# Attention and quantised layer: a second, feature-major copy of the input in place of token turns on TensorE

**Profile.** One profiled execution on the slowest core, in us unless ns is written; L12 is line 12 of the kernel. 1 busy time (PEld: TensorE's weight loads), 2 busy tenths in 40 slices (PEclk: granted clock), 3 DMA queues, 4 the chain that ended last, 5 costly groups with the idle time before them and its releaser, 6 DMA issues.

```text
span 3209.4 us, 70497 instructions
## 1 busy us (share of the span) xinstructions
PE 3005.5 (94%) x26296; PEld 2656.3 (83%) x26368; DVE 2294.1 (71%) x4397; ACT 1666.1 (52%) x3021; POOL 1018.8 (32%) x1580
## 2 busy tenths in 40 slices
...
DMA packets 117440, 158.00 MB, mean 49 GB/s; under 512 B 9280, under 2 KB 74816, under 8 KB 112448
## 3 DMA queue, kind: packets, MB, share of 16 engines
...
## 4 chain that ended last, share of the span: by engine, by line
issue 71%; POOL 28%; POOLq 1%; SPq 0%; DMA 0%; DVE 0%; ACT 0%
POOL PR L456 6%; POOL ZB L464 5%; POOL RSTD L436 4%; POOL XR L452 4%; POOL ZB L465 4%; POOL NMR L437 1%; POOL RSTD L434 1%; POOL NMR L435 1%; POOLq L152 1%; POOL ML L447 0%; POOL MH L446 0%; SPq L320 0%; SPq L317 0%; DMA VBIAS<-in_L_attn_bqkv_dram 0%; DVE RAMAX L915 0%
## 5 line engine op out<-in xcount | busy, mean ns | idle before, releaser
L304 POOL TENSOR_TENSOR TINY<-HALF 128x1 f32<-128x1 f32 x8 | 1.5, 193 | 1348.0 <-PE SBANK L583 1348.0
L456 POOL TENSOR_TENSOR PR<-PR,SM 128x1024 f32<-128x1024 f32 x128 | 242.7, 1907 | 292.9 <-DVE SM L1071 292.9
L947 DVE SCALAR_TENSOR_TENSOR KT<-WORK,BIAS,KT 64x512 fp32r<-64x512 f32 x256 | 192.0, 750 | 170.8 <-ACT KT L752 168.2
L473 PE MATMUL SBANK<-XH,WQH 128*128 128x256 f32 x1024 | 298.0, 291 | 0.0
L473 PE MATMUL WORK<-WSH,XH 128*128 128x256 f32 x1024 | 297.1, 290 | 0.4 <-issue 0.3
L474 PE MATMUL WORK<-WSL,XH 128*128 128x256 f32 x1024 | 292.0, 285 | 0.0
L475 PE MATMUL WORK<-WSH,XL 128*128 128x256 f32 x1024 | 291.7, 285 | 0.0
L475 PE MATMUL SBANK<-XH,WQL 128*128 128x256 f32 x1024 | 289.4, 283 | 0.0
L474 PE MATMUL SBANK<-XL,WQH 128*128 128x256 f32 x1024 | 289.3, 282 | 0.0
L464 POOL TENSOR_TENSOR ZB<-ZB,RSC 128x512 f32<-128x512 f32 x128 | 165.5, 1293 | 382.0 <-ACT ZB L884 381.5
L752 ACT ACTIVATE KT<-WORK,BIAS 64x512 fp32r<-64x512 f32 x256 | 174.9, 683 | 201.4 <-PE WORK L475 198.0
...
## 6 DMA issues: line engine op xcount, KB each, us to landing
XRAW<-_attn_hidden_states_dram SPq DMA_DIRECT2D x128, 256.0 KB, 4.6
XR<-_attn_hidden_states_dram SPq DMA_DIRECT2D x128, 256.0 KB, 2.7
out_dram<-ZB SPq DMA_DIRECT2D x128, 256.0 KB, 2.1
...
```

The costliest lines, as they stand in the source:

```text
L456: nc.gpsimd.tensor_tensor(pr, pr, SM[:, s, :].rearrange("p (h a) -> p h a", a=1).to_broadcast([P, HEADS, LM]), ALU.mult).then_inc(b_norm, 1)
L473: nc.tensor.matmul(out_ap, lh, rh, start=start, stop=False)
L947: ins = nc.vector.scalar_tensor_tensor(KT[other, q, toks], w[r, :], BIAS[r, G + g:G + g + 1], KT[r, q, toks].bitcast(F32), ALU.add, sub)
```

**Old kernel.**

| what | value |
|---|---|
| median of 3 runs | 3209.69 us (3204.02 to 3212.77) |
| profiled execution, its own time | 3211.17 us |
| its span in the profile | 3209.4 us |
| TensorE (PE) busy | 3005.5 us, 94% |
| VectorE (DVE) busy | 2294.1 us, 71% |
| ScalarE (ACT) busy | 1666.1 us, 52% |
| GpSimd (POOL) busy | 1018.8 us, 32% |
| first turn of tokens starts | 48.2 us |
| first key product (WORK<-XH,WKH) starts | 73.2 us |
| 48 to 73 us: PE, DVE, ACT, POOL busy | 17.81, 19.13, 9.20, 0.00 us |
| granted TensorE clock, mean | 0.987 of full speed |

**Computes.**

```python
qkv = x @ Wqkv + bqkv                      # q, k, v: (8, 16, 2048, 32); q *= 1/sqrt(32)
q_l, k_l = q, k averaged over 32 tokens    # 64 landmarks
attn1 = softmax(q @ k_l.T); attn2 = softmax(q_l @ k_l.T); attn3 = softmax(q_l @ k.T)
inv = attn2
for _ in range(6):
    KV = attn2 @ inv
    inv = 0.25 * inv @ (13 I - KV @ (15 I - KV @ (7 I - KV)))
a = (attn1 @ (inv @ (attn3 @ v))) @ Wout + bout
x = layernorm(x + a)
q_x, q_rhs = int8 by row maximum of x, int8 by column maximum of rhs
x = layernorm(x + (q_x @ q_rhs) * scales)
```

**Change tried.** The host lays out a second copy of the input, feature-major in blocks of 256 tokens: in_turned[b, duo, p, c, k] is feature c*128+p of token duo*256+k. XRAW is loaded from it. ScalarE copies XRAW to XH, VectorE sums groups from XRAW, and GpSimd subtracts XH from XRAW into XL, each on 128 x 1024 elements per duo. The XT steps leave TensorE's table and the ring of work banks and enter GpSimd's table. XT steps are 8 per sequence instead of 16. The order of many other steps in all four tables differs too. The residual XR is still loaded token-major.

```diff
-RING = [s for s in PE_STEPS if s[0] in ("XT", "K", "V", "ET", "YT", "AT", "TU") or s[0] == "TR" and s[2] == 0]
+RING = [s for s in PE_STEPS if s[0] in ("K", "V", "ET", "YT", "AT", "TU") or s[0] == "TR" and s[2] == 0]
...
-            def load_x(b, t):
-                sp.dma_start(XRAW[:, :, t * P:(t + 1) * P], x_t[bass.ds(b * TILES + t, 1)].rearrange("a p (c k) -> p (a c) k", k=P)
-                             ).then_inc(x_loaded[t], 16)
+            def load_x(b, d):
+                toks = slice(d * 256, (d + 1) * 256)
+                sp.dma_start(XRAW[:, :, toks], x_c[bass.ds(b * DUOS + d, 1)].rearrange("a p c k -> p (a c) k")
+                             ).then_inc(x_loaded[d], 16)
...
+            def x_low(b, d):
+                toks = slice(d * 256, (d + 1) * 256)
+                pool.wait_ge(xt_hi, b * DUOS + d + 1)
+                pool.wait_ge(xs_done, b * DUOS + d + 1)
+                nc.gpsimd.tensor_tensor(XL[:, :, toks], XRAW[:, :, toks], XH[:, :, toks].bitcast(F32), ALU.subtract
+                                        ).then_inc(xt_lo, 1)
...
+                    if kind == "XT":
+                        if not last:
+                            x_low(b + 1, at[0])
+                        continue
...
+            for d in range(DUOS):
+                x_low(0, d)
...
-            def turn_tokens(b, t, w):
-                pe.wait_ge(x_loaded[t], b * 16 + 16)
-                for c in range(KC):
-                    mm = nc.tensor.transpose(w[:, c * P:(c + 1) * P], XRAW[:, c, t * P:(t + 1) * P], IDENT[:])
-                mm.then_inc(xt_ready, 1)
...
             def keys(b, g, c, w):
-                pe.wait_ge(xt_lo, b * TILES + 4 * c + 4)
+                pe.wait_ge(xt_lo, b * DUOS + 2 * c + 2)
...
-            def x_hi(b, t, w):
-                act.wait_ge(xt_ready, b * TILES + t + 1)
-                nc.scalar.copy(XH[:, :, t * P:(t + 1) * P], w[:].rearrange("p (c k) -> p c k", c=KC)).then_inc(xt_hi, 1)
+            def x_hi(b, d):
+                toks = slice(d * 256, (d + 1) * 256)
+                act.wait_ge(x_loaded[d], b * 16 + 16)
+                nc.scalar.copy(XH[:, :, toks], XRAW[:, :, toks]).then_inc(xt_hi, 1)
...
-            def x_lo(b, t, w):
-                dve.wait_ge(xt_hi, b * TILES + t + 1)
-                nc.vector.tensor_tensor(XL[:, :, t * P:(t + 1) * P], w[:].rearrange("p (c k) -> p c k", c=KC),
-                                        XH[:, :, t * P:(t + 1) * P].bitcast(F32), sub).then_inc(xt_lo, 1)
-
-                nc.vector.tensor_reduce(XS[:, :, t * 4:(t + 1) * 4],
-                                        w[:].rearrange("p (c s j) -> p c s j", c=KC, j=SEG), X, ALU.add
+            def x_sums(b, d):
+                dve.wait_ge(x_loaded[d], b * 16 + 16)
+                nc.vector.tensor_reduce(XS[:, :, d * 8:(d + 1) * 8],
+                                        XRAW[:, :, d * 256:(d + 1) * 256].rearrange("p c (s j) -> p c s j", j=SEG), X, ALU.add
                                         ).then_inc(xs_done, 1)
```

More of the change, by code:

```diff
@@ L61 @@
 PE_STEPS = steps("""
[L62 to L76, removed]
@@ L77 @@
-TU5.1 FF5.0 AT6.0 AT6.1 FF5.1 PJ6.0 PJ6.1 TR7.0.0 TR7.0.1 TR7.1.0 TR7.1.1 XT11 TU6.0 TU6.1 FF6.0 AT7.0 AT7.1
-XT12 FF6.1 XT13 PJ7.0 XT14 XT15 PJ7.1 K0.0 K0.1 TU7.0 TU7.1 FF7.0 FF7.1 K0.2 K0.3
+V0.0 V0.1 LM V0.2 LMT V0.3 V0.4 SIM S0.0 S0.1 S0.2 S0.3 V0.5 V0.6 PINV0 V0.7 ET0.0 PINV1 S1.0 S1.1 S1.2 ET0.1
+PINV2 S1.3 K1.0 K1.1 AV0.0 AV0.1 ET0.2 PINV3 S2.0 ET0.3 K1.2 PINV4 K1.3 S2.1 ET1.0 AV0.2 AV0.3 PINV5 ET1.1 ET1.2
+S2.2 S2.3 PINV6 AV1.0 ET1.3 AV1.1 PINV7 YT0 AV1.2 AV1.3 ET2.0 PINV8 S3.0 S3.1 S3.2 S3.3 ET2.1 PINV9 K2.0 K2.1
@@ new lines @@
+AV2.0 AV2.1 ET2.2 S4.0 PINV10 ET2.3 K2.2 PINV11 AV2.2 ET3.0 S4.1 AV2.3 YT1 S4.2 PINV12 ET3.1 K2.3 V1.0 AV3.0
+V1.1 ET3.2 S4.3 PINV13 AV3.1 YT2 V1.2 ET3.3 AV3.2 S5.0 PINV14 S5.1 V1.3 V1.4 K3.0 V1.5 K3.1 ET4.0 S5.2 S5.3
+PINV15 AV3.3 ET4.1 K3.2 V1.6 K3.3 PINV16 ET4.2 AV4.0 AV4.1 PINV17 ET4.3 V1.7 YT3 PINV18 AV4.2 S6.0 S6.1 PINV19
+ET5.0 S6.2 AV4.3 S6.3 ET5.1 ET5.2 PINV20 AV5.0 AV5.1 ET5.3 PINV21 YT4 AV5.2 AV5.3 S7.0 S7.1 PINV22 ET6.0 ET6.1
+S7.2 PINV23 ET6.2 AV6.0 YT5 PINV24 S7.3 AV6.1 PINV25 ET6.3 AV6.2 ET7.0 Q0.0 AV6.3 PINV26 ET7.1 Q0.1 YT6 PINV27
@@ new lines @@
+AV7.0 AV7.1 ET7.2 ET7.3 PINV28 SI0.0 AV7.2 AV7.3 SI0.1 PINV29 Q1.0 Q1.1 YT7 TR0.0.0 PINV30 TR0.0.1 TR0.1.0
+TR0.1.1 MFIN SI1.0 SI1.1 AT0.0 AT0.1 Q2.0 PJ0.0 PJ0.1 Q2.1 TR1.0.0 TR1.0.1 TR1.1.0 TR1.1.1 SI2.0 TU0.0 TU0.1
+SI2.1 AT1.0 AT1.1 FF0.0 FF0.1 PJ1.0 PJ1.1 TR2.0.0 Q3.0 Q3.1 TR2.0.1 TR2.1.0 TR2.1.1 TU1.0 SI3.0 TU1.1 SI3.1
+AT2.0 AT2.1 FF1.0 FF1.1 PJ2.0 PJ2.1 TR3.0.0 TR3.0.1 TR3.1.0 TR3.1.1 Q4.0 Q4.1 TU2.0 AT3.0 AT3.1 FF2.0 SI4.0
+SI4.1 TU2.1 PJ3.0 FF2.1 Q5.0 Q5.1 PJ3.1 TR4.0.0 TR4.0.1 TR4.1.0 TR4.1.1 SI5.0 TU3.0 TU3.1 AT4.0 AT4.1 FF3.0
@@ L79 @@
+FF3.1 SI5.1 PJ4.0 PJ4.1 TR5.0.0 TR5.0.1 Q6.0 Q6.1 TR5.1.0 TU4.0 TR5.1.1 TU4.1 FF4.0 SI6.0 FF4.1 SI6.1 AT5.0
+AT5.1 Q7.0 Q7.1 PJ5.0 PJ5.1 TR6.0.0 TR6.0.1 TR6.1.0 TR6.1.1 SI7.0 SI7.1 TU5.0 TU5.1 FF5.0 AT6.0 AT6.1 FF5.1
+PJ6.0 PJ6.1 TR7.0.0 TR7.0.1 TR7.1.0 TR7.1.1 TU6.0 TU6.1 AT7.0 AT7.1 FF6.0 FF6.1 PJ7.0 PJ7.1 K0.0 K0.1 TU7.0
+TU7.1 FF7.0 FF7.1 K0.2 K0.3
 """)
 ACT_STEPS = steps("""
-V0.0 XSB LM V0.1 V0.2 LMT V0.3 V0.4 V0.5 SIM V0.6 PINV0 EXP0.0 EXP0.1 V0.7 EXP0.2 EXP0.3 ET0.0 PINV1 K1.0 ET0.1
-ET0.2 K1.1 K1.2 ET0.3 EXP1.0 EXP1.1 K1.3 ET1.0 EXP1.2 EXP1.3 YC0 ET1.1 PINV5 PINV6 ET1.2 ET1.3 EXP2.0 EXP2.1 YC1
@@ L83 @@
[L83 to L97, removed]
+XSB V0.0 LM V0.1 V0.2 LMT V0.3 V0.4 SIM V0.5 PINV0 V0.6 EXP0.0 EXP0.1 EXP0.2 V0.7 PINV1 ET0.0 EXP0.3 ET0.1 K1.0
@@ new lines @@
+EXP1.0 K1.1 ET0.2 ET0.3 EXP1.1 EXP1.2 EXP1.3 K1.2 K1.3 ET1.0 YC0 PINV5 ET1.1 PINV6 ET1.2 ET1.3 EXP2.0 EXP2.1
+EXP2.2 EXP2.3 ET2.0 ET2.1 YC1 K2.0 EXP3.0 K2.1 ET2.2 EXP3.1 EXP3.2 PINV10 EXP3.3 ET2.3 K2.2 PINV11 ET3.0 ET3.1
+YC2 K2.3 V1.0 V1.1 ET3.2 EXP4.0 EXP4.1 ET3.3 V1.2 V1.3 V1.4 EXP4.2 EXP4.3 K3.0 V1.5 K3.1 ET4.0 ET4.1 PINV15 YC3
+K3.2 EXP5.0 V1.6 K3.3 PINV16 ET4.2 ET4.3 EXP5.1 EXP5.2 V1.7 EXP5.3 ET5.0 YC4 ET5.1 PINV20 ET5.2 ET5.3 EXP6.0
+EXP6.1 PINV21 YC5 EXP6.2 EXP6.3 ET6.0 ET6.1 ET6.2 EXP7.0 EXP7.1 PINV25 ET6.3 ET7.0 EXP7.2 YC6 EXP7.3 Q0.0 ET7.1
@@ new lines @@
+PINV26 Q0.1 ET7.2 ET7.3 YC7 EX0.0 EX0.1 XT0 Q1.0 Q1.1 TD0.0.0 PINV30 TD0.0.1 TD0.1.0 TD0.1.1 MFIN AD0.0 AD0.1
+EX1.0 Q2.0 EX1.1 XN0.0 Q2.1 TD1.0.0 TD1.0.1 XN0.1 RO0.0 TD1.1.0 TD1.1.1 RO0.1 QZ0.0 QZ0.1 EX2.0 AD1.0 AD1.1
+SC0.0 EX2.1 SC0.1 TD2.0.0 XN1.0 Q3.0 XN1.1 RO1.0 Q3.1 TD2.0.1 TD2.1.0 TD2.1.1 RO1.1 ON0.0 ON0.1 QZ1.0 QZ1.1
+EX3.0 AD2.0 AD2.1 SC1.0 EX3.1 SC1.1 XN2.0 TD3.0.0 TD3.0.1 TD3.1.0 TD3.1.1 Q4.0 RO2.0 XN2.1 Q4.1 QZ2.0 ON1.0
+AD3.0 ON1.1 RO2.1 AD3.1 SC2.0 XT1 QZ2.1 EX4.0 SC2.1 EX4.1 Q5.0 Q5.1 XN3.0 TD4.0.0 TD4.0.1 TD4.1.0 ON2.0 XN3.1
@@ new lines @@
+RO3.0 TD4.1.1 RO3.1 QZ3.0 QZ3.1 AD4.0 ON2.1 AD4.1 EX5.0 SC3.0 SC3.1 XT2 TD5.0.0 EX5.1 TD5.0.1 XN4.0 XN4.1 Q6.0
+RO4.0 RO4.1 Q6.1 QZ4.0 QZ4.1 TD5.1.0 TD5.1.1 ON3.0 ON3.1 SC4.0 AD5.0 AD5.1 SC4.1 EX6.0 EX6.1 XT3 XT4 Q7.0 Q7.1
+ON4.0 TD6.0.0 TD6.0.1 TD6.1.0 TD6.1.1 ON4.1 XN5.0 XN5.1 RO5.0 RO5.1 QZ5.0 QZ5.1 SC5.0 EX7.0 AD6.0 AD6.1 SC5.1
+EX7.1 TD7.0.0 TD7.0.1 TD7.1.0 XN6.0 TD7.1.1 XN6.1 RO6.0 RO6.1 QZ6.0 ON5.0 QZ6.1 AD7.0 ON5.1 AD7.1 SC6.0 SC6.1
+XT5 XT6 XT7 ON6.0 XN7.0 K0.0 XN7.1 RO7.0 K0.1 ON6.1 RO7.1 QZ7.0 QZ7.1 SC7.0 SC7.1 K0.2 K0.3 ON7.0 ON7.1
@@ L98 @@
 """)
 DVE_STEPS = steps("""
[L100 to L114, removed]
@@ L115 @@
-XT12 XT13 YA7.0 XT14 XT15 ZS6.1 YA7.1 AM7.0 K0.0 AM7.1 K0.1 ZS7.0 K0.2 ZS7.1 K0.3
+XSB V0.0 V0.1 V0.2 LMT V0.3 V0.4 SIM M0.0 M0.1 V0.5 M0.2 M0.3 MAX0 V0.6 V0.7 M1.0 M1.1 ET0.0 ET0.1 PINV2 M1.2
+M1.3 MAX1 K1.0 K1.1 ET0.2 ET0.3 PINV3 K1.2 M2.0 PINV4 K1.3 ET1.0 YC0 ET1.1 M2.1 M2.2 M2.3 MAX2 ET1.2 ET1.3 PINV7
+YT0 PINV8 ET2.0 M3.0 ET2.1 YC1 M3.1 M3.2 M3.3 PINV9 MAX3 K2.0 K2.1 ET2.2 ET2.3 K2.2 YT1 ET3.0 M4.0 PINV12 ET3.1
+M4.1 M4.2 YC2 K2.3 V1.0 V1.1 ET3.2 M4.3 MAX4 PINV13 YT2 ET3.3 V1.2 PINV14 V1.3 V1.4 K3.0 M5.0 V1.5 M5.1 K3.1
@@ new lines @@
+ET4.0 M5.2 M5.3 ET4.1 YC3 MAX5 K3.2 V1.6 K3.3 ET4.2 ET4.3 PINV17 V1.7 PINV18 YT3 M6.0 M6.1 PINV19 ET5.0 M6.2 YC4
+ET5.1 M6.3 MAX6 ET5.2 ET5.3 YT4 M7.0 M7.1 YC5 PINV22 ET6.0 ET6.1 PINV23 M7.2 ET6.2 PINV24 M7.3 MAX7 YT5 ET6.3
+ET7.0 ET7.1 YC6 YT6 Q0.0 PINV27 Q0.1 ET7.2 ET7.3 PINV28 SH0.0 SH0.1 SU0.0 YC7 SU0.1 PINV29 YT7 Q1.0 Q1.1 TD0.0.0
+TD0.0.1 TD0.1.0 TD0.1.1 MFIN SH1.0 SH1.1 AD0.0 AD0.1 SU1.0 Q2.0 SU1.1 YA0.0 XT0 YA0.1 AM0.0 Q2.1 TD1.0.0 TD1.0.1
+AM0.1 TD1.1.0 TD1.1.1 SH2.0 SH2.1 AD1.0 AD1.1 SU2.0 SU2.1 XT1 ZS0.0 YA1.0 YA1.1 ZS0.1 AM1.0 Q3.0 AM1.1 TD2.0.0
@@ new lines @@
+Q3.1 TD2.0.1 TD2.1.0 TD2.1.1 SH3.0 SH3.1 AD2.0 AD2.1 SU3.0 SU3.1 ZS1.0 YA2.0 YA2.1 XT2 AM2.0 TD3.0.0 TD3.0.1
+TD3.1.0 TD3.1.1 ZS1.1 AM2.1 Q4.0 Q4.1 XT3 AD3.0 AD3.1 SH4.0 SH4.1 YA3.0 SU4.0 SU4.1 Q5.0 ZS2.0 Q5.1 YA3.1
+TD4.0.0 AM3.0 TD4.0.1 AM3.1 TD4.1.0 TD4.1.1 ZS2.1 SH5.0 AD4.0 AD4.1 SU5.0 SH5.1 ZS3.0 YA4.0 YA4.1 SU5.1 AM4.0
+AM4.1 TD5.0.0 TD5.0.1 Q6.0 Q6.1 ZS3.1 TD5.1.0 TD5.1.1 SH6.0 SH6.1 AD5.0 AD5.1 ZS4.0 SU6.0 SU6.1 ZS4.1 Q7.0 Q7.1
```

(81 more changed lines are left out.)

**Forecast.** TensorE was taken as the bound: 3,210 - 45 (turns) - 10 (head) - 10 (bank waits) + 10 (new waits) = 3,155, less a few us for a shorter VectorE queue: 3,150 us, 8 times in 10 between 3,105 and 3,195.

**After the run.** Run time went down by 2.2%.

| | before | changed |
|---|---|---|
| median | 3211.23 us (4 runs, 3204.02 to 3213.77) | 3140.79 us (4 runs, 3133.37 to 3142.82) |
| ratio | | 0.9781, 95% interval 0.9768 to 0.9793 |
| profiled execution, its own time | 3211.17 us | 3133.37 us |
| its span | 3209.4 us | 3131.4 us |
| mean granted TensorE clock | 0.987 | 0.986 |

A forecast was written before the change was run, and what follows sets the result against it.

The forecast's parts named there:

- 45 us for the turns: Loop: taking token turns off TensorE for the 112 tiles behind the head saves 45 to 50 us, taken as 45 net.
- TensorE's time as the bound (94% busy): Whole kernel: TensorE, busy for 94% of the span, sets the time; its largest wait is 60.5 us for rounded rows.
- The pace of 0.10 us: TensorE's token turns: neighbours overlap, so one turn costs 0.10 us and four cost 0.40 to 0.45 us.
- The row of the four turns in front of a 2.28 us stall: TensorE at 787.84 us: four turns stand as fill before a stall, so not all turns cost what they take.
- The head, 10 us: Before the first key product: VectorE holds it until 73.2 us; afterwards GpSimd paces at 2.6 us per duo; gain about 10 us.
- 10 us of new waits from GpSimd's blocks: Mostly second phase: 56 more GpSimd blocks, 145 us, delay some roots or normalisations, charged as 10 us of TensorE waits.
- 10 us of bank waits gone: TensorE's waits for token sums on a shared work bank, 11.8 us, partly in the head, vanish; 10 us counted.
- The way to the other side, 145 us of delay from GpSimd: Second phase latency-bound: 56 GpSimd blocks delay by 145 us against 65 gained, about 3,290 us; slower by over 0.3%: 0.07.

**Why the prediction hit the time and missed the cause.**

The prediction was 3,150 us, between 3,105 and 3,195; the median was 3140.8 us, 70 us under the kernel before. The main cause of the 70 us is the new order of the steps in the second phase, with 15 to 17 us from the head beside it. With the old order and all else as in the changed kernel the time was 3207.5 us (0.998 to 0.9999 of before): no turn of tokens, and next to no gain. With the old order put back in the first phase alone it was 3142.7 us. So 65 us hang on the order of the second phase. And with the turns' TensorE work put back into the changed kernel as a load that nobody reads, ahead of its largest wait, it was 3145.3 us, 4.5 us more. That the sum of the prediction came so near is luck: its largest term, 45 us for the turns, stood about where an effect stood for which it had no term.

The two changes do not simply add up. The order is worth 65 us once the turns are gone. With the turns' work in place as a load ahead of the largest wait it is still worth about 50 us beside the head. With the same load ahead of the products of attn1, behind their waits, the time was 3195.3 us, and the order was worth next to nothing beside the head. The new order with the real turns, which need a work bank and readers, was not run.

- **TensorE's time as the bound (94% busy).** This step failed. The share was as high, 94%, after 74 us of its work had gone, and 92% with the old order put back. Not every microsecond of TensorE's work is worth one. What stands ahead of a wait for the chain through VectorE, GpSimd and ScalarE to the rounded rows can be added at almost no cost: with the load there that wait shrank from 81.3 to 34.9 us. What stands on the way into that chain costs its time and more.
- **45 us for the turns in the loop.** The pace of 0.10 us was read rightly. The step from "a turn takes 0.10 us" to "a turn less saves 0.10 us" failed: 448 turns less in the old order made each sequence 1.7 us longer, and 448 more in the new order cost 4.5 us or 54.5 us by where they stood. The row of the four turns in front of a 2.28 us stall had hinted at it; it was priced at a few us instead of at nearly all of it. The loop did get shorter, by 55 us in the profiled execution and by an estimated 47 us in the median one (70.4 less 16.7 for the head and 6.2 for the last sequence), but not by the turns alone.
- **The order of the tables.** The sum had no term for it. It is the largest: 65 us. Set against the kernel with the old order put back, 52 us are TensorE waits (233.2 to 181.6) and 17 us are clock loss in the median run (69 to 52); they add up to 69 against 67 us. The wait for the rounded rows is hardly part of it (85.5 to 81.3 us); many small waits for other results are.
- **The head, 10 us.** Right in kind, too small: the first key product came at 55.2 us instead of 73.2, and the first subtraction for the landmarks (XSB, once per sequence) 16.7 us earlier. GpSimd's blocks took 2.37 us where 2.6 was taken, and VectorE, with one pass of 1.22 us per duo in place of four of 0.68, no longer held anything; key products ran between the blocks with 3.0 us of waits for them after the first.
- **10 us of new waits from GpSimd's blocks, 10 us of bank waits gone.** The exchange happened: the wait for the rounded rows grew by 20.8 us, and the waits on the token sums (11.8), on keys (11.4) and on the normalisation (8.1) left; the sum without the first wait fell from 139 to 126 us. That the blocks cause the growth is likely and not shown. With the split moved to VectorE the wait for the rounded rows was back at 60.4 us in the new order, but other waits came (36.9 us for a work bank that VectorE reads) and the time was 3182.2 us against 3140.8. In the old order that wait did not fall (88.9 against 85.5 us), at 3211.3 us against 3207.5. Moving the blocks bought nothing; what they cost on GpSimd was not measured apart.
- **The way to the other side, 145 us of delay from GpSimd.** It did not happen with one block per step, but its mechanism is real with more: with GpSimd's new work doubled the kernel lost 114 us for 143 us of added work.
- **The clock.** No term stood for it. In the median run of the changed kernel it took about 52 us, against 38 to 45 before, so it gave nothing and took some 10 us. It also adds to other prices: with GpSimd's work doubled 51 us, with the old order 17 us, with the load ahead of the products 9 us, all against the changed kernel.

The clock belongs to the price of a wait. With the old order put back, a wait of 3.88 us was followed by 8 us at a granted clock of 0.57. The Trainium skill, "TensorE: Matmul & The Clock Gate", section "HAM oscillation — how this bites in real kernels", says that a wait in a matmul loop can throttle the array to half rate and that the penalty is half of the throttled time. The trace agrees: products of 128x256 started every 0.21 us until 7 us behind the wait and every 0.12 us then.

The books of the two profiles do not close. Outside the head the changed kernel's span is 61 us shorter. The turns' 47 us at their pace and 7 to 13 us fewer waits, less 2 us of clock, are 52 to 58; the last 3 to 9 us stay unassigned. These are books and not causes: the old order had the same 47 us less work and lost them again to waits and clock.
